# Later loads of the early sums' tiles, and another order of VectorE's work in the summing stage

### What does this kernel compute?

```python
# x: 6250 nodes x 256, 100000 edges sorted by dst, edge_index = [src, dst]
def _L0_gnn_ref(h6_all, edge_index, edge_weight, W, b, W1, b1, W2, b2):
    row, col = edge_index[0], edge_index[1]      # row = src, col = dst
    ...                                          # self-loops with weight 1 are appended
    deg = segment_sum(ew_sl, row_sl, N)
    dinv = where(deg > 0, rsqrt(deg), 0.0)
    norm = dinv[row_sl] * ew_sl * dinv[col_sl]
    msgs = (h6_all @ W)[col_sl] * norm[:, None]
    h7 = segment_sum(msgs, row_sl, N) + b
    return relu(h7 @ W1 + b1) @ W2 + b2

x = x + _L0_gnn_ref(_layernorm(x), edge_index, edge_weight, ...)
x = x + _L0_ffn_ref(_layernorm(x)[None], ...)[0]    # 8 experts, top 2, router on the normed rows
x = x + _L1_gnn_ref(edge_index, _layernorm(x), edge_type_8, ...)
x = x + _L1_ffn_ref(_layernorm(x)[None], ...)[0]    # 6 experts, top 2
```

### What was edited?

SP's loads of two early sums' tiles stood at the start of each block from 24 on. They now stand in the block's first round, between the loads of destination numbers for the second and the third group; for that the first round is written out and further rounds follow in a conditional loop. In the summing stage VectorE's step had the order: head's sum and statistics, places, block's sum, head's norm. It now has: head's sum and statistics, block's sum, head's norm, places.

```diff
--- before.py
+++ after.py
@@ -291,17 +291,29 @@
             return (nc.s_assert_within(e.snap(lo + j * UW), 0, T - UW, skip_runtime_bounds_check_because=why),
                     e.snap((before + j) * UW), e.snap((before + j) * 16))
 
-        def message_groups(e, step, first_b=0, end_b=B, begin=None, end=None):
+        def message_groups(e, step, first_b=0, end_b=B, begin=None, within=None, end=None):
 
             with e.Fori(first_b, end_b) as b:
                 lo, rounds, before = block_row(e, DST, b)
                 if begin is not None:
                     begin(b, before)
-                with e.Fori(0, rounds) as j:
+
+                def one_round(j):
                     t0, _, _ = this_round(e, DST, lo, before, j)
                     first, landed = e.snap((before + j) * GROUPS), e.snap((before + j) * (16 * U))
                     for g in range(GROUPS):
+                        if within is not None and isinstance(j, int) and g == GROUPS - 1:
+                            within(b)
                         step(b, g, e.snap(t0 + g * U), e.snap(first + g), landed)
+
+                if within is None:
+                    with e.Fori(0, rounds) as j:
+                        one_round(j)
+                else:
+                    one_round(0)
+                    with e.If(rounds > 1):
+                        with e.Fori(1, rounds) as j:
+                            one_round(j)
                 if end is not None:
                     end(b)
 
@@ -434,7 +446,7 @@
                     sp.dma_start(R3[:, UH * P * h:UH * P * (h + 1)].bitcast(i32),
                                  dst_line[:, ds(edge, UH * P)].broadcast_to([P, UH * P])).then_inc(dst_in[h], 16)
 
-            def load_parts(b, before):
+            def load_parts(b):
                 pair = pair_of(sp, b)
                 for k in range(2):
                     n = sp.snap(pair + k)
@@ -450,7 +462,7 @@
             for g in range(GROUPS):
                 sp.wait_ge(scattered[g], kept_rounds * (16 * U) + ZEROED)
                 sp.sem_inc(loads_begun, 1)
-            message_groups(sp, load_dst, HALF, 2 * HALF, begin=load_parts)
+            message_groups(sp, load_dst, HALF, 2 * HALF, within=load_parts)
             message_groups(sp, load_dst, 2 * HALF, B)
             phase_end(sp)
 
@@ -1226,8 +1238,6 @@
                         one_hots0(b + 1, 1 - par, following[3], 0)
                 if head is not None:
                     head_sum(head)
-                if place is not None:
-                    route0_places(place)
                 if b is not None:
                     last_round = dve.snap(before + rounds - 1)
                     add_sums0(b, par, last_round, True)
@@ -1235,6 +1245,8 @@
                     dve.sem_inc(agg_ready, 1)
                 if head is not None:
                     head_norm(head)
+                if place is not None:
+                    route0_places(place)
                 return following
 
             e8 = C[:, C_I8:C_I8 + 8]
```

### Where does the old version spend its time?

One profiled execution on the slowest core, in us unless ns is written; L12 is line 12 of the kernel. 1 busy time (PEld: TensorE's weight loads), 2 busy tenths in 40 slices (PEclk: granted clock), 3 DMA queues, 4 the chain that ended last, 5 costly groups with the idle time before them and its releaser, 6 DMA issues. The chain is left out here.

```text
span 4014.6 us, 84463 instructions
## 1 busy us (share of the span) xinstructions
PE 3268.4 (81%) x18223; PEld 2650.0 (66%) x18224; DVE 2020.3 (50%) x6484; ACT 1281.2 (32%) x3607; POOL 2191.5 (55%) x2588
## 2 busy tenths in 40 slices
PE   4465666566666659888879799988999999999999
PEld 3354444455555547777679444447999999999998
DVE  8843433444444436666634354544555555555554
ACT  4233333333333321111135211112334443333444
POOL 1067777766666644444422323317666666666663
PEclk9977887787778879999989899998999999999999
DMA  4044444555555556656544344343333333333332
GB/s 139 0 143 138 145 145 142 168 174 173 173 175 183 167 175 185 179 179 181 176 135 132 103 156 157 146 165 113 96 96 96 96 96 96 95 97 95 95 96 56
DMA packets 310729, 537.84 MB, mean 134 GB/s; under 512 B 49346, under 2 KB 239685, under 8 KB 304284
## 3 DMA queue, kind: packets, MB, share of 16 engines
q1 hardware_dynamic: 210156, 271.86, 22.0%
q0 software_dynamic: 100528, 265.47, 20.3%
HBM read 342.48 MB, written 208.24 MB: 137 GB/s over the span
## 5 line engine op out<-in xcount | busy, mean ns | idle before, releaser
L555 POOL DMA_INDIRECT msgs_sorted<-R,idx x882 | 881.4, 999 | 383.9 <-issue 190.3
L670 POOL DMA_INDIRECT R<-hx_rows,idx x882 | 839.3, 952 | 343.7 <-issue 211.1
L1557 PE MATMUL PS<-R 128*128 (+1 forms) x1764 | 549.2, 473 | 169.5 <-DVE R L1007 168.6
L851 ACT ACTIVATE R<-PS,KC 128x128 f32<-128x128 f32 x1176 | 431.8, 367 | 674.0 <-PE PS L1815 611.5
L1815 PE MATMUL PS<-R 128*128 128x128 f32 (+1 forms) x4704 | 598.7, 277 | 0.0
L1815 PEld LDWEIGHTS PS<-R 128*128 128x128 f32 x4704 | 567.5, 192 | 31.1 <-ACT R L851 16.3
L1557 PEld LDWEIGHTS PS<-R 128*128 128x128 f32 x1764 | 410.5, 242 | 250.1 <-issue 170.5
L713 ACT ACTIVATE R<-PS,R 128x256 f32<-128x256 f32 x882 | 369.8, 477 | 453.3 <-PE PS L1557 453.0
L1758 PE MATMUL PS<-R 128*128 128x256 f32 x1764 | 403.1, 387 | 19.6 <-DMA R<-hx_rows,idx 19.4
L1758 PEld LDWEIGHTS PS<-R 128*128 128x128 f32 x1764 | 338.5, 193 | 75.8 <-issue 16.7
L1699 PE MATMUL PS<-R 128*128 128x512 f32 x784 | 354.1, 604 | 13.6 <-DVE R L1347 11.4
(11 more groups left out here) (318 smaller groups left out, 4379.9 us busy)
## 6 DMA issues: line engine op xcount, KB each, us to landing
R<-msgs_sorted SPq DMA_DIRECT2D x98, 792.0 KB, 5.0
R<-in_dst_rows SPq DMA_DIRECT2D x294, 192.0 KB
hx_rows<-R SPq DMA_DIRECT2D x49, 1024.0 KB, 3.9
R<-msgs_sorted SPq DMA_DIRECT2D x50, 660.0 KB, 4.2
msgs_sorted<-R,idx POOLq DMA_INDIRECT x882
R<-hx_rows,idx POOLq DMA_INDIRECT x882, 2.7
R<-routed_rows SPq DMA_DIRECT2D x105, 128.0 KB, 2.0
expert_rows<-R POOLq DMA_DIRECT2D x105, 128.0 KB, 2.0
```

What stands on the lines that cost most here:

```text
L555: pool.indirect_dma_start(msgs, bass.IndirectOffsetOnAxis(ap=idx[:, slot:slot + 1], axis=0), msg[:, slot, :], None, bounds_check=last_row, ...
L670: pool.indirect_dma_start(rows_in[:, u, :], None, hx, bass.IndirectOffsetOnAxis(ap=idx[:, u:u + 1], axis=0),).then_inc(got[u], 16)
L851: nc.scalar.activation((H1, H2)[layer][:, e % 2, m, :], PB[3 + i % 3][:, 0:P], ACT.Relu, bias=KC[:, k0:k0 + 1]).then_inc(hid1_moved, 1)
L1557: pe.matmul(PB[u][:, 0:D], oneh[:, u, :], XS[:, ds(b, 1), :], start=True, stop=True).then_inc(exp_done, 1)
```

### How fast was the old version?

| | before |
|---|---|
| median of 3 runs | 4018.24 us (4010.0 to 4018.72) |
| profiled execution, its time | 4016.57 us |
| profiled execution, its span | 4014.6 us |
| TensorE matmul busy | 3268.4 us (81%) |
| VectorE busy | 2020.3 us (50%) |
| ScalarE busy | 1281.2 us (32%) |
| GpSimd busy | 2191.5 us (55%) |
| indirect stores of messages (L555) | 882, 881.4 us busy, 383.9 us idle before them |
| VectorE's one-hots of the messages (L1007) | 294, 139.4 us busy, 363.2 us idle before them |
| matmuls of the summing stage (L1589) | 1200, 322.4 us busy, 34.3 us idle before them |

### What did the forecast say?

Message-stage blocks beside early sums were taken as bound by waits, then by GpSimd; summing steps by VectorE's sequence. 4018 - 112 (message stage) + 8 (queued rows) - 10 (summing stage) = 3904 us, range 3876 to 3950.

### What happened to the run time?

New time over old: 0.9829, so faster.

The kernel takes 3947.59 us (median of 8 runs, 3945.45 to 3948.81) against 4017.26 us before (8 runs): a ratio of 0.9829, 95% interval 0.9818 to 0.984. That is 69.7 us less, where 114 us were forecast, and just inside the top of the range.

| | before | after | difference |
|---|---|---|---|
| span | 4014.6 us | 3945.8 us | -68.8 |
| TensorE's last expansion of the message stage starts | 1449.4 us | 1344.2 us | -105.2 |
| summing stage's first matmul starts | 1480.8 us | 1382.5 us | -98.3 |
| from its first matmul to its last | 511.0 us | 536.7 us | +25.7 |
| from there to the end | 2022.8 us | 2026.6 us | +3.8 |

A forecast was written before the change was run, and what follows sets the result against it.

The forecast's parts named there:

- a chain of waits: Message stage beside the early sums: waits across TensorE, SP and VectorE, not GpSimd, were said to set 28.0 us a block.
- The message stage's 112 us: Message stage: blocks fall from 28.0 us to GpSimd's 23.35 us, 4.65 us each, 112 us over 24 blocks.
- GpSimd's 23.35 us a block: Message stage: GpSimd's pace for a block's 18 indirect stores, expected to become the limit after the change.
- The 8 us set aside for rows queued behind parts: Message stage: third group's rows now queue behind the parts, giving back 5 to 10 us; 8 in the sum.
- the queue behind the part loads: Message stage: destination rows queue behind part loads issued after TensorE's products; moving the loads frees 6.5 us a block.
- 10 us to be won: Summing stage: places fill VectorE's wait, at most 25 us over 47 steps; 10 us counted, as later places delay dispatch.
- VectorE's 14.5 us of waiting ahead of the second one-hots: Summing stage: taken as VectorE's wait for rows, 14.5 us in 27 steps, which the moved places would fill.
- VectorE's own sequence sets the step: Summing stage: VectorE's sequence, not TensorE's wait for the sum, was said to set the step of some 10.4 us.
- TensorE's shorter wait: Summing stage: shortening TensorE's wait for the sum, 26.1 us in 27 steps, was said to give little by itself.

### Why was the prediction right about the gain and too high on its size?

**The main cause holds.** The prediction said that beside the early sums GpSimd isn't the limit, that a chain of waits is (TensorE's part products, SP's part loads behind them, the destination rows behind those, VectorE's one-hots), and that moving the part loads cuts the chain below GpSimd's pace. With the loads moved alone the kernel took 0.9747 of its time (3921.6 against 4023.8 us). VectorE's waits for destination rows fell from 212.6 to 9.4 us between 820 and 1260 us, the span from the products' end to the next expansion from 7.3 us to 0.5 us (one block each), and GpSimd went from 75 stores in 120 us to 92. That shorter wait, 28.0 us a block cut to 23.9 us, is what made the kernel faster.

**The message stage's 112 us were 98, because GpSimd's own pace is slower beside the early sums.** The sum took GpSimd's 23.35 us a block from a window without early sums. The 28.0 us before were right for the average of the 24 blocks; the pace after is 23.9 us, and 24 times the 0.57 us more is the missing 14 us. GpSimd never stood still for more than 0.32 us between these stores, neither before block 24 nor behind it, so rows that come late are not the reason: its stores themselves take 18.4 us a block instead of 17.8 us. All 89 stores longer than 1.02 us (the others took 0.97 to 1.02 us) ran beside operations of VectorE, and none of the 132 stores without VectorE beside them did so; that VectorE's additional work makes them longer fits this, but no run parts it. The 8 us set aside for rows queued behind parts were thus not spent on them: with the part loads a whole group earlier still, the second group's rows waited 3.49 us a block, and the kernel took the same time (3917.6 against 3921.6 us, ratios 0.9737 and 0.9747).

**Which part of the wait counted was left open by the prediction.** It named the queue behind the part loads, and had both of them begin when the products end; SP issued the first at 925.43 us, before that, and only the second, with the rows behind it, waited for the last product. With the loads in their old place but a sixth of the bytes, only some 20 us came back: of the 6.5 us a block the bytes were 1.2 us, and the wait for the products with the rows' own trip 5.3 us.

**The step that failed is the summing stage: 10 us to be won became 26 us lost.** The prediction read VectorE's 14.5 us of waiting ahead of the second one-hots as a wait for rows, which the places would fill. It is no wait for anybody: in that time VectorE's sequencer branches to the loop's start, loads the block's table entry (0.31 us) and works on registers until the one-hots, 1.09 us in every other step, and with the places ahead of it it was 1.33 us. The profile put it down to TensorE's matmuls, whose semaphore the same instruction also tests, but the count that it tests for was reached with the block two steps earlier. Nothing could be filled. That VectorE's own sequence sets the step was right, and it should have led to zero or less: another order of a sequence that never waits wins nothing by filling waits, and what it does to the overlaps decides. The order alone made the kernel slower, 1.0057 of before (4045.6 against 4023.8 us), and the summing stage 539.3 us long instead of 511.0; with both halves it is 536.7 us.

**Where the 0.55 us a step come from.** The steps come in pairs, and grew from 10.05 and 10.81 us to 10.58 and 11.36 us. First, small operations of VectorE that meet GpSimd's work are held: one took 0.69 us and another 0.27 us in a pair before, where 0.16 us is their unhindered time; now operations of 0.16 to 0.22 us take 0.52 to 0.68 us in every step, and in some pairs one takes 0.84 us, since the stores, which follow the places, fall later. Without these stores the new order's step was 10.51 us instead of 10.97 us, and the same operations took 0.16 and 0.17 us. The Trainium skill ("SBUF — State Buffer", section "SBUF: two separate sides") says that VectorE and GpSimd share a port pair as "an exclusive lock, not a bandwidth split", which an operation with two inputs in SBUF may need too. The trace agrees in that a held operation ends just behind the store, as at 1579.29 against 1579.16 us; it doesn't bear out the page's "for the whole instruction", since an operation with two inputs in SBUF that began 0.35 us into a store ran in its 0.16 us. Averaged over 19 pairs of steps the held operations are 0.54 us of the 1.1 us by which a pair grew. Second comes lost overlap: 0.24 us at the table's read, and 0.19 us in the other step, where the one-hots used to begin 0.09 us ahead of the norm's end and now begin 0.10 us behind the cast's. The remaining 0.13 us are spread over small gaps. How the old order runs without the stores wasn't tried, so this split rests on the durations of single operations.

**TensorE's shorter wait brought nothing.** It was said that it gives little by itself; TensorE still waits 1.1 us a step for the sum. TensorE's new waits for late one-hots aren't the cause of the loss either: they came to 4.6 us in 29 steps, 0.16 us a step of the 0.55, and VectorE waits for nothing that they delay. With the places made behind the next step's one-hots the kernel took 0.98 of before's time and its steps 10.81 us: there the later dispatch delayed GpSimd's scale, and VectorE's norm waited 1.27 us on average for it in every other step.

### What carries over to other kernels?

Before a load in a queue that must wait for another engine, put the loads that this engine's next work needs: the wait with the rows' trip behind it took 5.3 us a block ahead of the first group's rows, and cost nothing behind them. Take the pace of an engine that will become the limit from a stretch in which its neighbours do what they will do then: 23.35 us a block without the early sums were 23.9 us with them, and that was 14 us of the forecast. When an engine's own sequence sets the step, moving a piece within it wins nothing by itself; look at what the moved piece uncovers (a table read, the overlap of two long operations) and at which work of a neighbour it moves on top of which operation. And a wait of the same length in every second step, at the start of a loop's body, should be checked against the program's register reads before it is taken for the engine that the profile names.

### What did the runs show of the hardware that was not expected?

- VectorE and GpSimd hold each other, both ways. An addition of 128x1 elements took 0.16 us, and 0.52 to 0.70 us beside an indirect store of GpSimd, and when it took that long it ended 0.11 to 0.14 us behind the store; without the stores one operation of 0.23 us took 0.78 us beside a GpSimd addition of 128x256 elements. A GpSimd copy of 128x2 elements took 0.18 us, and 0.92 us in the 20 cases where it ended 0.04 us behind VectorE's one-hots of 1.02 us. GpSimd's indirect stores of messages took 0.97 us undisturbed and up to 1.78 us beside VectorE's operations.
- Destination rows (192 KB a load) were there 4.0 us after their issue with two small loads ahead of them, and 5.2 us with 1.6 MB ahead of them in the queue (medians of 21 blocks 3.8 and 5.4 us): most of the trip is not these bytes.
- VectorE's read of a table entry, with the register operations around it, costs 1.3 us of idle engine, of which it hides only what the operation issued last still takes. The load itself is 0.31 us of it.
